# Waits on TensorE's progress ahead of GpSimd's scatters and sends in a decoder layer with routed experts

## The diff under test

Each of the 32 scatters is now one call `scatter(m, t, k)`. Those of the first three batches each wait first for a count of TensorE's features (`z_full`) or numerators (`num_done`) of the batch then in attention; in `after_head`, half-steps from `2 * SCATTER_HEAD` on are spread by `PACE`. (`SCATTER_HEAD[m < NB - 2]` is 14 for batches 0 and 1 and 10 for batch 2; a head past 15 is one of the next batch.) Those of the last batch wait for counts of `gu_full` from 6 to 12, and each send from s = 4 on waits for a count of `gu_full` from 13 up to 38.

```diff
@@ -266,9 +266,11 @@
 
         WARM = 6
         FIRST = 3
-        PE_MIXER, PE_Y2, ACT_Y2, DVE_Y2, POOL_LN2 = 2, 6, 6, 3, 2
-        POOL_NORM = 3
-        SCATTER = (10, 11, 12, 13)
+        PE_MIXER, PE_Y2, ACT_Y2, DVE_Y2 = 2, 6, 6, 3
+        SCATTER_HEAD = (10, 14)
+        PACE = (0, 1, 3, 5, 6, 8, 9, 11)
+        BURST = 4
+        BURST_GATES = (6, 6, 7, 8, 9, 10, 11, 12)
         HALVES = 2
         ACT_Y3, ACT_TWICE, ACT_SECOND = (5, 7), (5, 9), (8, 11)
         PE_Y3, PE_LOGITS, PE_RANKS = (5, 7), (6, 8), (8, 11)
@@ -535,39 +537,53 @@
             def batch4(t, m):
                 return t[:, m:m + 1, :, :] if isinstance(m, int) else t[:, bass.ds(m, 1), :, :]
 
-            def scatter(m, t):
-
-                if t == 0:
+            def scatter(m, t, k):
+
+                if (t, k) == (0, 0):
                     pool.wait_ge(dest_done, m + 1)
                     pool.sem_inc(waits_passed, 1)
                     wait_alone(pool, y3_twice, m + 1)
                     wait_alone(pool, route, m * ROUTE_STEPS + ROUTE_STEPS + 1)
-                for k in range(TOPK):
-                    g.indirect_dma_start(
-                        out=xs, out_offset=bass.IndirectOffsetOnAxis(ap=slot_i[:, m % 2, t, k:k + 1], axis=0),
-                        in_=rows[:, m % 2, k, t, :], in_offset=None).then_inc(sent[m % 2], 16)
-
-            def attention(n, m):
-                for k in range(H):
-                    if m is None and k == POOL_LN2:
-                        ln2(NB - 1)
-                    if m is not None and k == POOL_NORM:
-                        third_norm(m)
-                    for t in range(TPB):
-                        if m is not None and k == SCATTER[t]:
-                            scatter(m, t)
-            def last_routing():
-                third_norm(NB - 1)
-
-            over_batches(pool, attention, last_routing)
+                g.indirect_dma_start(
+                    out=xs, out_offset=bass.IndirectOffsetOnAxis(ap=slot_i[:, m % 2, t, k:k + 1], axis=0),
+                    in_=rows[:, m % 2, k, t, :], in_offset=None).then_inc(sent[m % 2], 16)
+
+            def after_head(n, half):
+
+                f = n * H + half // 2
+                if half % 2:
+                    pool.wait_ge(num_done, f - LAG + 1)
+                else:
+                    pool.wait_ge(z_full, f + 1)
+
+            def scatters(n, m):
+
+                first = 2 * SCATTER_HEAD[m < NB - 2]
+                for i in range(TOPK * TPB):
+                    after_head(n, first + PACE[i])
+                    scatter(m, i // TOPK, i % TOPK)
+
+            for n in range(1, NB):
+                if n == 1:
+                    ln2(NB - 1)
+                third_norm(n - 1)
+                scatters(n, n - 1)
+            third_norm(NB - 1)
+
+            def last_scatters():
+                for i in range(TOPK * TPB):
+                    pool.wait_ge(gu_full, BURST_GATES[i])
+                    scatter(NB - 1, i // TOPK, i % TOPK)
 
             def send(s, j, turn):
+                if s >= BURST:
+                    pool.wait_ge(gu_full, BURST_GATES[-1] + 1 + (s - BURST) * (RUN - 1 - BURST_GATES[-1]) // (RUN - BURST))
                 wait_alone(pool, yo_done, s + 1)
                 g.indirect_dma_start(
                     out=ys, out_offset=bass.IndirectOffsetOnAxis(ap=xb[:, s % XRING, P:P + 1].bitcast(I32), axis=0),
                     in_=yo[:, s % XRING, :], in_offset=None, bounds_check=NO_DEST - 1, oob_is_err=False).then_inc(y_sent[s % XRING], 16)
 
-            pipeline(pool, [(2, send)], beside={5: [lambda t=t: scatter(NB - 1, t) for t in range(TPB)]})
+            pipeline(pool, [(2, send)], beside={5: [last_scatters]})
 
 
         @block.scalar
```

## What the kernel has to compute

```python
def _layernorm(x, axis=-1, eps=1e-05):
    ...
# x: (4, 512, 128), context: (4, 77, 128)
x = x + attn(_layernorm(x))                  # a mixer over the batch axis, silu-gated
# _L0_xattn_ref, 16 heads, 128 random features
    qp = _relu_kernel(q, proj)
    kp = _relu_kernel(k, proj)
    kvs = jnp.einsum('blhm,blhd->bhmd', kp, v)
    num = jnp.einsum('blhm,bhmd->blhd', qp, kvs)
    ks_sum = jnp.sum(kp, axis=1)
    den = jnp.einsum('blhm,bhm->blh', qp, ks_sum)
    att = num / den[..., None]
    return jnp.einsum('blhd,hdk->blk', att, Wo)
# _L0_ffn_ref, 8 experts, 2 for each of 2048 tokens
    routing = jax.nn.softmax(xf @ router_w.T, axis=-1)
    top_w, top_i = lax.top_k(routing, K)
    top_w = top_w / jnp.sum(top_w, axis=-1, keepdims=True)
    combine = combine.at[jnp.arange(N)[:, None], top_i].add(top_w)
    g = jnp.einsum('nd,ehd->neh', xf, w_gate)
    u = jnp.einsum('nd,ehd->neh', xf, w_up)
    h = jax.nn.silu(g) * u
    y = jnp.einsum('neh,edh->ned', h, w_down)
    out = jnp.einsum('ned,ne->nd', y, combine)
```

## Baseline

| what | value |
|---|---|
| time, median of 3 runs | 307.88 us (306.1 to 310.2) |
| the profiled execution's own time | 305.2 us |
| its span | 303.5 us |
| mean granted TensorE clock | 0.939 |
| PE (TensorE matmul) busy | 259.3 us (85%) |
| DVE (VectorE) busy | 186.3 us (61%) |
| ACT (ScalarE) busy | 162.4 us (54%) |
| POOL (GpSimd) busy | 124.5 us (41%) |
| scatters, L546 | x32, 977 ns each |
| sends, L566 | x39, 977 ns each |

### Its profile

The page is one execution under the profiler, slowest core; times in us unless marked ns, Lnnn a source line. Parts: engine busy times, 40 slices in busy tenths (PEclk is TensorE's granted clock), DMA queues, the critical chain, the costliest instruction groups (busy, mean ns, idle before and its releaser), DMA issues.

```text
span 303.5 us, 5721 instructions
## 1 busy us (share of the span) xinstructions
PE 259.3 (85%) x1697; PEld 221.1 (73%) x1697; DVE 186.3 (61%) x713; ACT 162.4 (54%) x343; POOL 124.5 (41%) x183
## 2 busy tenths in 40 slices
PE   6999999999999999997999699778971899889700
PEld 3858686776889998995999488667861899889700
DVE  4678678696588888884888398757650222222206
ACT  2565564655777777773777366342530555445400
POOL 4648999441010001054104510711567466556520
PEclk9999999999999999999799979959996799999965
DMA  7999999940040000001000100257661688674048
GB/s 200 267 216 184 178 181 181 183 56 2 1 138 2 2 1 1 2 26 44 3 0 29 45 1 2 81 159 218 180 201 53 162 241 256 196 220 119 32 142 281
DMA packets 38446, 34.05 MB, mean 112 GB/s; under 512 B 3581, under 2 KB 31234, under 8 KB 38288
## 3 DMA queue, kind: packets, MB, share of 16 engines
q1 hardware_dynamic: 35312, 28.96, 43.3%
q0 software_dynamic: 2272, 4.24, 4.0%
q10 hardware_dynamic: 832, 0.49, 0.6%
HBM read 19.80 MB, written 14.32 MB: 112 GB/s over the span
## 4 chain that ended last, share of the span: by engine, by line
PE 68%; DVE 11%; issue 7%; another core or an unknown queue 5%; DMA 3%; POOL 2%; ACT 2%; ACTq 0%; POOLq 0%; DVEq 0%; SPq 0%
PE num L1294 15%; PE bank L1381 8%; PE num L1391 5%; PE bank L1255 5%; PE num L1233 4%; PE bank L246 4%; PE bank L248 4%; DVE X L929 4%; PE bank L247 4%; PE num L246 3%; PE num L248 2%; PE num L247 2%; PE bank L1166 2%; PE bank L1197 2%
## 5 line engine op out<-in xcount | busy, mean ns | idle before, releaser
L1294 PEld LDWEIGHTS num<-kvw_sb,q 128*128 128x128 f32 x512 | 70.3, 200 | 15.3 <-issue 8.6
L929 DVE SCALAR_TENSOR_TENSOR X<-num,rden,X 128x128 f32<-128x128 f32 x256 | 75.8, 342 | 4.6
L1294 PE MATMUL num<-kvw_sb,q 128*128 128x130 f32 x512 | 72.0, 286 | 7.0 <-DVE X L929 6.9
L666 ACT ACTIVATE relu_z<-bank 128x512 f32<-128x512 f32 x64 | 38.1, 595 | 32.6 <-PE bank L248 19.5
L546 POOL DMA_INDIRECT dispatched<-rows,slot_i x32 | 31.3, 977 | 51.1 <-DVE slot_i L1010 41.5
L566 POOL DMA_INDIRECT expert_out<-yo,xb x39 | 38.1, 977 | 29.2 <-issue 17.3
L1117 DVE TENSOR_TENSOR hid<-bank,silu_g 128x256 f32<-128x256 f32 x39 | 16.4, 422 | 51.2 <-ACT silu_g L694 31.2
L1381 PE MATMUL bank<-xT,wgu_sb 128*128 128x128 f32 x312 | 42.9, 282 | 2.3 <-issue 1.9
L583 ACT ACTIVATE q<-relu_z 128x512 f32<-128x512 f32 x64 | 40.4, 632 | 6.7 <-DVE acc L844 0.8
L1381 PEld LDWEIGHTS bank<-xT,wgu_sb 128*128 128x128 f32 x312 | 39.0, 196 | 3.0 <-issue 2.9
L1391 PE MATMUL num<-wd_sb,hid 128*128 x156 | 25.7, 288 | 12.0 <-issue 7.2
(11 more groups left out here) (173 smaller groups left out, 414.3 us busy)
## 6 DMA issues: line engine op xcount, KB each, us to landing
wgu_sb<-in_wgu SPq DMA_DIRECT2D x39, 256.0 KB
dispatched<-pad_row SPq DMA_DIRECT2D x3, 2795.0 KB, 35.4
xb<-dispatched SPq DMA_DIRECT2D x39, 65.0 KB
y_back<-expert_out SPq DMA_DIRECT2D x4, 512.0 KB, 4.9
wd_sb<-in_wd SPq DMA_DIRECT2D x1, 1024.0 KB, 4.8
out<-X SPq DMA_DIRECT2D x4, 256.0 KB, 2.5
X<-in_x SPq DMA_DIRECT2D x3, 256.0 KB, 6.6
expert_out<-yo,xb POOLq DMA_INDIRECT x39
```

Source lines behind the costliest of these rows:

```text
L666: a.activation(relu_z[:, k % 2, :], z_bank[k % 2], ACT.Relu).then_inc(relu_done, 1)
L929: ins = v.scalar_tensor_tensor(tile_of(n, t), banks[:, t // 2, t % 2, 0:P], rden[:, f % 2, t:t + 1], tile_of(n, t), ALU.mult, ALU.add)
L1294: last = nc.tensor.matmul(num[:, 2 * (h % 2) + t // 2, HA * (t % 2):HA * (t % 2 + 1)], q[:, h % 4, part], kvw_h, start=True, stop=True)
```

## A guess before measuring

It took the loop of TensorE, ScalarE and VectorE as the bound, with GpSimd off it, and four holes on the path. It summed 307.9 - 18.5 (holes) - 7 (clock, shorter waits) + 2 (experts) = 284 us, range 275 to 296.

## On the chip

Run time went down by 2.9%.

The changed kernel took 298.29 us (median, 297.59 to 300.05) beside 308.07 us (306.1 to 310.2) for the kernel before: ratio 0.9709, 95% interval 0.9663 to 0.9756. The forecast was 284 us with a range of 275 to 296 us: the direction was right, the gain 9.8 us in place of 24. The ratios here compare fast runs only; two of the four runs of the kernel with two powers among eight scatters were slow (305.84 and 307.07 us) and are left out.

What follows compares the result with a forecast made beforehand.

Steps and rivals of the forecast that it cites:

- the clock and shorter waits: Around the four holes: TensorE's granted clock drops after each and shorter waits surround them; 7 us estimated for both.
- Dense indirect DMAs hold back the other engines: At runs of eight back-to-back scatters: dense issuing by GpSimd holds back signals between the other engines, making four holes, 18.5 us.
- The hole closes at once when GpSimd stops: At the new waits: when TensorE stops, GpSimd stops too, so a hole closes at once, not at the run's end.
- The attention's three holes: In attention, at or just behind the ends of eight scatters: holes of 4.93, 4.26 and 2.95 us, all counted as gain.
- off the loop: Where the change acts: GpSimd only issues indirect DMAs, outside the loop of TensorE, ScalarE and VectorE; no size given.
- The fourth hole of 6.39 us: In the experts' phase, at or just behind the end of eight scatters: on the path, its whole 6.39 us counted as gain.
- 2 us back in the experts' phase: Experts' phase may become GpSimd-bound or keep small holes, and rows scattered late may be awaited once: 2 us lost.
- 35 sends that need 44 us against 37 us: Experts' phase: sends at 0.96 + 0.30 us take 44 us; their 26 gating blocks take 37 us at 1.44 us each.

## Afterwards

### Why the prediction was wrong in size

**What was measured.** 308.07 us became 298.29 us, where 284 us (275 to 296) had been forecast. The main cause of the gain, and of its size: with the waits the experts' phase starts 7.2 us earlier (first gate-and-up product at 200.81 us in place of 208.05), and the phase itself is as long as before, 77.0 us after 76.9. That is nearly all of the 7.7 us by which the two traces differ. With the waits ahead of the 24 scatters in attention alone the ratio to before was 0.974, with the waits in the experts' phase alone 0.993, with both 0.971. The forecast's sum had a gain of 23.5 us: 12.1 for three holes in attention, 6.4 for one in the experts' phase, 7 for the clock and shorter waits, less 2. Against the traces, the attention's terms with the 7 fell short by 11.9 us and the experts' terms by some 4.4.

**Dense indirect DMAs hold back the other engines: right.** The forecast read the holes that way, from ScalarE idling for 4.36 us at the end of eight scatters 0.30 us apart. A power of 1.04 us put behind the third and the sixth of each eight scatters, with no wait on TensorE, removed the holes that lay within the scatters of attention, and the experts started at 200.02 us, about as early as with the change (that trace was 1.0 us ahead before the first scatter). VectorE's multiply-add into X took 342 ns on average before and after, so its work isn't slowed; it and the others start late. The Trainium skill, GPSIMD Engine Reference, section "1. Specifications", says that GpSimd's SBUF interfaces are shared with VectorE; that sharing can't be the whole story here, as ScalarE is held up as well: at 142.57 us it took up features that TensorE had ended near 138.4 us.

**The hole closes at once when GpSimd stops: half right.** It closes 0.7 to 1.1 us after GpSimd's last DMA where the change makes GpSimd pause, and the pauses are 1.2 to 2 us long. The first hole of attention shrank from 4.36 to 2.03 us of ScalarE's idle time; it didn't vanish. GpSimd's own wait is satisfied late too: one send went out 2.7 us after the product it waited for had ended, and for the last 1.5 us of these GpSimd was idle.

**The attention's three holes, 4.93 + 4.26 + 2.95 = 12.1 us, with the 7 us for the clock and shorter waits: mis-sized, and the larger part of the miss.** Together they gave 7.2 us. Behind the first, second and third eight scatters the changed kernel was 1.3, 4.3 and 7.7 us ahead, so the stretches with the three holes gave 1.3, 3.0 and 3.4 us. Three things are in the traces. The holes were halved, not removed (ScalarE's idle time was 2.03, 1.95 and 1.39 us at those places). Part of a hole is made up behind it: TensorE had filled two banks with features by 140.0 us, and in the kernel before ScalarE's head behind the first hole starts at 142.57 us and the next two 1.2 us apart, where those ahead of the hole (135.24 and 136.89 us) are 1.6 us apart:

```profile
143.80 0.58 ACT L666 ACTIVATE relu_z<-bank 128x512 f32<-128x512 f32 x1
...
145.01 0.58 ACT L666 ACTIVATE relu_z<-bank 128x512 f32<-128x512 f32 x1
```

And where a hole is gone, GpSimd is next on the path: the forecast had it off the loop, but the next batch's norm stands behind its eight scatters, and the experts' first rows behind the landing of the last one. With the powers, where ScalarE had no hole at all within the scatters, the gain by the experts' start was still only 7.0 us, and the scatters made up 28% of the chain from 136 to 182 us. The clock did come back (0.85 to 1.00 in the stretch from 174 to 208 us), but its worth is within those 7.2 us.

**The fourth hole of 6.39 us gone, and 2 us back in the experts' phase: the step that failed outright.** The forecast had the right count beside it, 35 sends that need 44 us against 37 us for the 26 blocks that gate them, and then charged 2 us; the sum gave this phase 4.4 us, and it gave none. Measured: 8.9 us gained up to block 10 and 9.0 us lost from there to the last block (2.0 us a block where the kernel before took 1.7). Spreading the last eight scatters over seven blocks holds the sends back to nine blocks behind their own; GpSimd then issues three or four with mostly 0.30 us between them, the other engines stop, GpSimd pauses 1.2 to 2 us, and so on to the end. The long hole of the kernel before had not been a loss by itself: in it GpSimd issued the last scatters and the three sends that had fallen behind, and then waited 3.17 us for the next result.

**What sets the experts' phase.** Not the place of the waits. With the waits of the sends left out it was 81.2 us; that kernel also without the last eight scatters (their rows left out) had 68.2 us, 13.0 us less, on the same chip. With one send per block the blocks ended 6.6 us earlier, but the last sends then ran behind them, and from the first product to the last send it was 81.1 us beside 81.2 in the change and 81.5 before. So the runs point to GpSimd's number of indirect DMAs, 47 in that phase, at 1.27 us when dense and with a pause after every few. That is the likely cause and not a shown one: the run without the scatters also had fewer rows to write and one wait less for SyncE, and what costs the pauses wasn't measured by itself.

**The tail** is as the forecast left it, nearly unchanged: 13.8 us from the start of the last send to the end, 14.0 before. The last send starts at 282.04 us, its instruction takes 0.97 us, and the chain has its DMA landed 2.12 us after that start:

```profile
282.04 2.12 DMA expert_out<-yo,xb
284.24 3.37 DMA y_back<-expert_out
```

The Trainium skill, Perfetto Trace Analysis, section "DMA Instruction — SWDGE (GPSIMD)", says that such an instruction's end in the profile is the end of descriptor generation, not the landing of the data; the trace agrees, 0.97 against 2.12 us.

### What to carry to other kernels

When idle holes in several engines line up with a run of indirect DMAs on GpSimd, count the DMAs of the whole phase first. In attention, with 24 scatters in some 70 us, the holes could be made smaller or removed; in the experts' phase, where GpSimd must issue about one per 1.7 us, the delay only moved. In this attention a gap after every third DMA was enough, and whatever fills it must not delay GpSimd's other duties: with a power behind every one of the eight scatters of a batch the experts started 15.6 us later. And a hole's length in the chain isn't what its removal gives. Holes of 4.93, 4.26 and 2.95 us gave 1.3, 3.0 and 3.4 us, because the engines catch up behind a hole and because the engine that issues the DMAs is itself next on the path; follow that second path, too, before adding holes up.

### What the runs showed of the hardware that was not expected

- GpSimd, 1.27 us per indirect DMA and 0.30 us between two: in attention after five or six of them, among the experts' sends after two to four, ScalarE, VectorE and TensorE begin to start late, in part with releasers that the profile can't name ("remote"). In most of the holes they went on 0.6 to 2.0 us after the end of GpSimd's last one.
- The same DMAs with a 1.04 us power behind the third and the sixth of eight show none of it in attention (0.27 us of idle time at that place instead of 4.36).
- A 128x8 memset of 0.13 us between two DMAs doesn't space them: they stayed 1.27 us apart, and the hole stayed at 4.4 us.
- GpSimd's own semaphore waits are late as well during dense issue: a product that ended near 228.55 us released a send at 231.23 us, 1.49 us after GpSimd had ended the send before.

By which way the signals are held up no run here shows.
